# Attention with a feed-forward gate on eight cores: two PSUM banks evicted by ScalarE, a new plan of delays, buffers and tail blocks

### Which function is being tuned?

```
x: (8, 4096, 1024) float32, one (4096, 1024) element a core
xn = layernorm(x)
q, k, v = xn @ Wq.T + bq, xn @ Wk.T + bk, xn @ Wv.T + bv      # 16 heads of 64
q, k = rope(q), rope(k)
s = softmax(causal(q @ k.T / 8)) @ v @ Wo.T + bo
h = silu(xn @ w_gate.T / 127) * (xn @ w_up.T / 127)           # 3072 hidden, integer weights
g = silu(h @ w_down.T / 127)
out = x + s * g
```

### What was edited?

Of a gate fill, VectorE copies the gate bank and ScalarE the up bank; of a projection fill, VectorE copies the queries and ScalarE the keys. The plan's list of ScalarE gets both kinds of copy, ahead of exponentials. `DDELAY` goes from 7000 to 11000 and `NDELAY` from 13000 to 17000, and the assumed state at the start is moved. The first six weight buffers of the tail lie in `wqk`, free after the last projection, and the first context tile in `lnx`. Gate or up blocks of the tail's first tile, one at a time and at most four, may be put between the last fills; they go to the SS banks. ScalarE runs one Tanh on a single column ahead of attention.

```
-DDELAY = 7000
-NDELAY = 13000
+DDELAY = 11000
+NDELAY = 17000
...
-        rope_end = {(w, 0, tt): (0 if tt < 3 else 4000) for w in "QK" for tt in range(NROPED)}
-        fill_end, fill_free, tanh_end, cev_end = {}, 0, {}, {}
+        rope_end = {(w, 0, tt): (0, 0, 1500, 6200)[tt] for w in "QK" for tt in range(NROPED)}
+        fill_end, fill_free, tanh_end, cev_end = {}, 2800, {}, {}
...
-        dve = 4000
+        dve = 6200
...
             if act <= now:
-                if tanhs and copied[tanhs[0]] + to_act <= now and (ne > s or copied[tanhs[0]] + LATE <= now):
+                if ups and fill_end[ups[0]] + to_act <= now and self.fill[ups[0]][0] == "P":
+                    if P_busy["K"] < 0 or rope_end.get(("K",) + self.fill[P_busy["K"]][1:3], never) + to_act <= now:
+                        m = ups.pop(0)
+                        self.scalar.append(("K", m))
+                        act = now + 570
+                        fill_free = max(fill_free, act + 250)
...
+                elif ups and fill_end[ups[0]] + to_act <= now and len(waiting) - (ups[0] in waiting) == 0:
+                    m = ups.pop(0)
+                    self.scalar.append(("U", m))
+                    act = now + 480
+                    up_end[m] = now + 600
+                    fill_free = max(fill_free, act + 250)
+                elif tanhs and copied[tanhs[0]] + to_act <= now and (ne > s or copied[tanhs[0]] + LATE <= now):
...
-                        dve = now + {"G": 1200, "P": 1330, "V": 1200}[fk]
-                        fill_free = dve + 250
+                        dve = now + {"G": 600, "P": 670, "V": 1200}[fk]
+                        fill_free = max(fill_free, dve + 250)
...
-                elif fill_free <= now and not evicts:
+                elif fill_free <= now and not evicts and not ups:
...
+                elif s + 1 == n and self.parts < 4 and exp_end.get(n - 2 + self.parts // 2, never) + to_pe <= now and \
+                        (fill_free > now or evicts or taken < n or gates):
+                    pick = "g"
...
-        W = [wv_s[:, i * 1024:(i + 1) * 1024] for i in range(2)] + [lnx[:, i * 1024:(i + 1) * 1024] for i in range(9)]
+        W = [wqk[:, i * 1024:(i + 1) * 1024] for i in (4, 5, 0, 1, 2, 3)] + [lnx[:, i * 1024:(i + 1) * 1024] for i in range(5)]
-        ctile = [wqk[:, 0:4096], Vs[1]]
+        ctile = [lnx[:, 5120:9216], Vs[1]]
...
-        bank = F + [SS[:, i * 512:(i + 1) * 512] for i in range(4)] + C
+        bank = [SS[:, i * 512:(i + 1) * 512] for i in range(4)] + F + C
...
+                        elif what == "Z":
+                            sp.wait_ge(s_fill, 2 * k + 2)
+                            sp.wait_ge(s_conv, 16 * 6)
+                            for n in range(2, 6):
+                                load_weight(n)
...
-                        early = units == 16 * (NFILL - NPRE)
-                        if block == len(plan.blocks) - 1 and early:
-                            gate_group(0, 0)
-                        context_run(block)
-                        block += 1
+                        elif item == "g":
+                            gate_part(0, parts)
+                            parts += 1
+                        else:
+                            context_run(block)
+                            block += 1
...
+                act.activation(lnlg[:, 0:1], epsv, AF.Tanh)
...
+                    act.activation(qe[1], F[1], AF.Identity, bias=bks[:, g:g + 1]).then_inc(s_fev, 1)
...
+                    act.activation(uf, F[1], AF.Copy).then_inc(s_fev, 1)
...
-                        for f, u in zip(F, (gf, uf)):
-                            dve.tensor_copy(u, f).then_inc(s_fev, 1)
+                        dve.tensor_copy(gf, F[0]).then_inc(s_fev, 1)
...
-                            dve.tensor_scalar(qe[k], F[k], bias[:, g:g + 1], None, ALU.add).then_inc(s_fev, 1)
+                        dve.tensor_scalar(qe[0], F[0], bqs[:, g:g + 1], None, ALU.add).then_inc(s_fev, 1)
```

More of the change, by code:

```diff
@@ L129, in _rehearse @@
         step_end, group_done, taken = {}, {}, 0
-        rope_end = {(w, 0, tt): (0 if tt < 3 else 4000) for w in "QK" for tt in range(NROPED)}
-        fill_end, fill_free, tanh_end, cev_end = {}, 0, {}, {}
-        self.items, self.scalar, self.vector = {}, [], []
+        rope_end = {(w, 0, tt): (0, 0, 1500, 6200)[tt] for w in "QK" for tt in range(NROPED)}
+        fill_end, fill_free, tanh_end, cev_end = {}, 2800, {}, {}
+        self.items, self.scalar, self.vector, self.parts = {}, [], [], 0
         self.rope_at = {}
@@ L146, in _rehearse @@
         job, op = None, 0
-        copied, waiting = {}, []
+        copied, waiting, ups, up_end, key_end = {}, [], [], {}, {}
         P_busy = {"Q": -1, "K": -1}
@@ L153, in _rehearse @@
             if act <= now:
-                if tanhs and copied[tanhs[0]] + to_act <= now and (ne > s or copied[tanhs[0]] + LATE <= now):
+                if ups and fill_end[ups[0]] + to_act <= now and self.fill[ups[0]][0] == "P":
[4 more added lines that the diff above has]
+                        fill_free = max(fill_free, act + 250)
+                        P_busy["K"] = m
+                        key_end[self.fill[m][1:3]] = now + 690
+                        jobs.append((self.first[self.fill[m][1:3]], "K") + self.fill[m][1:3])
+                elif ups and fill_end[ups[0]] + to_act <= now and len(waiting) - (ups[0] in waiting) == 0:
[5 more added lines that the diff above has]
+                elif tanhs and copied[tanhs[0]] + to_act <= now and (ne > s or copied[tanhs[0]] + LATE <= now):
                     m = tanhs.pop(0)
@@ L180, in _rehearse @@
                         ok = fill_end[m] + to_dve <= now and \
-                            all(b < 0 or rope_end.get((w,) + self.fill[b][1:3], never) <= now for w, b in P_busy.items())
+                            (P_busy["Q"] < 0 or rope_end.get(("Q",) + self.fill[P_busy["Q"]][1:3], never) <= now)
                     else:
@@ L211, in _rehearse @@
                         if fk == "P":
-                            for w in "QK":
-                                jobs.append((self.first[g, tt], w, g, tt))
-                                P_busy[w] = m
+                            jobs.append((self.first[g, tt], "Q", g, tt))
+                            P_busy["Q"] = m
                 else:
@@ L223, in _rehearse @@
                                 continue
-                            if w == "U" and tanh_end[a] + to_dve > now:
+                            if w == "U" and max(tanh_end[a], up_end[a]) + to_dve > now:
+                                continue
+                            if w == "K" and key_end.get((a, b), 0) + to_dve > now:
                                 continue
@@ L310, in _rehearse @@
                     now_ = now
-                if pick == "s":
+                if pick == "g":
+                    self.items.setdefault(s, []).append("g")
+                    pe = now_ + 190 + 8 * unit
+                    self.parts += 1
+                elif pick == "s":
                     s += 1
@@ L351, in _rehearse @@
                             self.stored.setdefault(s + 1, []).append(("X", m))
+                        if cur == ("P", NG - 1, nIT - 1, 0):
+                            self.stored.setdefault(s + 1, []).append(("Z", m))
                         if cur[2] == nIT - 1:
@@ L354, in _rehearse @@
                         evicts.append(m)
+                        if cur[0] in "GP":
+                            ups.append(m)
                         cur = None
@@ L574, in load_context @@
                     if t == 0:
-                        pool.wait_ge(s_fill, 2 * NFILL)
+                        pool.wait_ge(s_hb, NGATE)
+                        for i in range(2):
+                            pool.wait_ge(s_hst[i], 16 * len(range(i, NGATE, 2)))
                     elif t == 1:
@@ L685, in _ @@
                             sp.wait_ge(s_conv, 16 * NW)
-                            for n in range(2, 6):
+                            for n in range(6, 10):
                                 load_weight(n)
@@ L690, in _ @@
                                 sp.wait_ge(s_hst[i], 16 * len(range(i, NGATE, 2)))
-                            for n in range(6, NW):
+                            for n in range(10, NW):
                                 load_weight(n)
@@ L792, in group_bank @@
                 def group_bank(n):
-                    if n < 2:
+                    if n < 4:
+                        pe.wait_ge(s_exp, NSTEP - 1 + n // 2)
+                    elif n < 6:
                         pe.wait_ge(s_fev, 2 * (NFILL - NPRE))
-                    elif n < 6:
-                        pe.wait_ge(s_exp, NSTEP)
                     elif n < 8:
@@ L810, in group_bank, with gate_part @@
                     return bank[n % 8]
[L812 to L821, removed]
+                def gate_part(t, k):
+                    n = NB * t + k
```

(53 more changed lines are left out.)

### What does the profiler show before the change?

One profiled execution on the slowest core, in us unless ns is written; L12 is line 12 of the kernel. 1 busy time (PEld: TensorE's weight loads), 2 busy tenths in 40 slices (PEclk: granted clock), 3 DMA queues, 4 the chain that ended last, 5 costly groups with the idle time before them and its releaser, 6 DMA issues.

```text
span 2192.1 us, 54738 instructions; the slowest of 8 cores (2174.3 to 2192.1 us)
## 1 busy us (share of the span) xinstructions
PE 2124.6 (97%) x20736; PEld 1020.5 (47%) x20736; DVE 1099.9 (50%) x2281; ACT 1256.1 (57%) x1442; POOL 100.7 (5%) x196
## 2 busy tenths in 40 slices
PE   4999999999999999999999999998999999999998
PEld 2644444555444455444455544433444444444443
DVE  5875575465566656566656567644123223223222
ACT  5787877878778878888877888873011010110110
POOL 0000000000000000000000000000001001000000
PEclk9999999999999999999999999999999999999999
DMA  9533133031412402212111201223876676675672
GB/s 263 139 58 67 36 61 74 25 63 45 77 41 55 81 16 62 64 33 53 48 24 33 58 24 46 63 56 119 276 250 189 210 250 184 215 249 186 213 212 91
DMA packets 137821, 236.16 MB, mean 108 GB/s; under 512 B 38752, under 2 KB 66016, under 8 KB 134752
## 3 DMA queue, kind: packets, MB, share of 16 engines
q1 hardware_dynamic: 118272, 165.04, 24.5%
q0 software_dynamic: 19296, 67.65, 13.7%
HBM read 217.16 MB, written 52.69 MB: 123 GB/s over the span
## 4 chain that ended last, share of the span: by engine, by line
PE 91%; DMA 4%; DVE 2%; issue 1%; ACT 0%; SPq 0%; DVEq 0%; ACTq 0%
PE FF L722 34%; PE CC L825 16%; PE SS L872 11%; PE FF L906 7%; PE SS L906 7%; PE SS L818 5%; PE FF L818 3%; PE CC L818 2%; PE SS L919 2%; PE CC L919 2%; PE CC L722 1%; DMA dns<-nrm 1%; DMA lnx<-wsc 1%; DMA rcu<-rec_d 1%; DMA PR<-x 1%
## 5 line engine op out<-in xcount | busy, mean ns | idle before, releaser
L973 ACT ACTIVATE PR<-SS 128x1024 bf16<-128x1024 f32 (+1 forms) x1088 | 1036.0, 997 | 238.2 <-PE SS L872 231.9
L722 PE MATMUL FF<-xnT,lnx 64*128 64x512 bf16 x4096 | 512.6, 377 | 12.7 <-DVE lnx L1090 8.1
L872 PE MATMUL SS<-QK 64*128 64x512 bf16 (+3 forms) x2304 | 380.8, 361 | 1.2 <-ACT PR L973 1.2
L722 PEld LDWEIGHTS FF<-xnT,lnx 64*128 64x128 bf16 x4096 | 208.5, 94 | 247.3 <-issue 64.1
L825 PE MATMUL CC<-PR,VT 128*32 128x512 bf16 (+3 forms) x4608 | 273.3, 361 | 0.0
L1090 DVE COPY lnx<-FF 128x512 f32<-128x512 f32 x256 | 164.8, 686 | 182.7 <-PE FF L722 182.0
L722 PE MATMUL FF<-xnT,wqk 64*128 64x512 bf16 x1824 | 230.6, 378 | 5.2 <-DVE VT L1077 2.5
L1009 ACT ACTIVATE rsc<-FF 128x512 bf16<-128x512 f32 x32 | 17.4, 594 | 379.2 <-PE FF L906 379.2
L906 PE MATMUL FF<-lnx,QK 128*128 128x512 bf16 x624 | 185.6, 379 | 3.1 <-DMA lnx<-wsc 3.1
L825 PEld LDWEIGHTS CC<-PR,VT 128*32 128x32 bf16 x4608 | 143.9, 97 | 94.4
L1211 DVE TENSOR_TENSOR PR<-SS,PR 128x512 f32<-128x512 f32 x32 | 22.0, 687 | 328.9 <-PE SS L919 328.9
(11 more groups left out here) (116 smaller groups left out, 1803.5 us busy)
## 6 DMA issues: line engine op xcount, KB each, us to landing
lnx<-wsc SPq DMA_DIRECT2D x261, 256.0 KB, 3.7
rcu<-rec_d SPq DMA_DIRECT2D x64, 256.0 KB
hid_d<-lnx SPq DMA_DIRECT2D x128, 128.0 KB, 4.5
QK<-hid_d SPq DMA_DIRECT2D x8, 2048.0 KB, 10.5
wqk<-wsc SPq DMA_DIRECT2D x59, 256.0 KB, 3.4
VT<-x POOLq DMA_DIRECT2D x22, 512.0 KB, 9.4
wsc<-wf_l POOLq DMA_DIRECT2D x40, 256.0 KB, 5.3
out<-VT POOLq DMA_DIRECT2D x40, 256.0 KB, 4.0
```

The costliest lines, as they stand in the source:

```text
L722: return pe.matmul(out, w[r], x[r], start=start, stop=stop, skip_group_check=True, tile_position=(64 * h, 0))
L872: mm = pe.matmul(Sl[s % 2][:, h * 512 + off:h * 512 + off + w], Ks[g % 2][64 * h:64 * h + 64, j * 128:(j + 1) * 128], q[64 * h:64 * h + 64 ...
L973: act.activation(P3[s % NP][:, :, 0:w], Sl3[s % 2][:, :, 0:w], AF.Exp, scale=0.125).then_inc(s_exp, 1)
```

### How long did it take before?

| | |
|---|---|
| median of 3 runs | 2189.7 us |
| profiled execution, its own time | 2193.8 us |
| its span (slowest core) | 2192.1 us |
| spans of the 8 cores | 2174.3 to 2192.1 us |
| TensorE busy | 2124.6 us (97%) |
| VectorE busy | 1099.9 us (50%) |
| ScalarE busy | 1256.1 us (57%) |

### What did the forecast say?

TensorE was taken to bound the kernel where the change acts; gains of 4 + 6 + 2 + 2 = 14 us took 2189.7 to 2176 us, 0.6% faster, with 2160 to 2194 us expected in 8 of 10 cases.

### Did it help?

New time over old: 1.0032, so close to no change.

| | before | after |
|---|---|---|
| median of the timed runs | 2187.9 us (10 runs) | 2195.6 us (10 runs) |
| ratio, 95% interval | | 1.0032, 1.0021 to 1.0043 |
| profiled execution, its own time | 2193.8 us | 2194.3 us |
| spans of the 8 cores | 2174.3 to 2192.1, median 2184.9 us | 2182.6 to 2192.8, median 2190.0 us |
| TensorE's last fill ends (8 cores, median) | 1496.3 to 1513.9, 1505.8 us | 1485.5 to 1493.4, 1490.8 us |

The change makes the kernel slower by 0.3%. In most sets of runs some had the cores of one or both dies at a lower granted clock and took longer, and the ratios leave those runs out while the medians in us keep them (by more than 1 us it matters once: the ScalarE copies alone, further down, give 2199.6 us over all six runs and 2196.2 over the other four).

What follows compares the result with a forecast made beforehand.

Steps and rivals of the forecast that it cites:

- In the middle I count nothing: Middle of attention: TensorE busy 299.6 of 300 us, so evictions off its path free nothing; 0 us counted.
- 88% was forecast: ScalarE over about 1,380 us: 185 more activations, an estimated 110 us, lift it from 80% to 88% busy, under TensorE.
- Gaps at the end of attention, 4 and 6 us, and 2 us at its start: 1412 to 1441 us: win 4; 1493 to 1521: 6 of 7.7, by blocks in gaps, halved copy waits; first fills' plan: 2.
- the cause given for the 4: 1412 to 1441 us: VectorE stood for a late denominator load; the longer planned delay should win about half, 4 us.
- The tail's only term: Tail: TensorE waits 3.1 us for weights; six buffers loaded earlier win about 2 us.
- The other side named: ScalarE copies between exponentials delay each by 0.6 us; a third of 185 score steps wait; 37 us lost, 2213 us.

### Why was the prediction wrong?

The forecast was 14 us faster, 2176 us; the kernel became 7.6 us slower, 2195.6 against 2187.9 us. The main cause is the order of transfers at the end of attention. TensorE's fills, the projection and gate work between the score steps, end 15 us sooner (medians of the cores, as the next two numbers), but the store of the last context tile starts only 2.3 us sooner, and SyncE issues the next weights and the first hidden tile behind that store. Meanwhile GpSimd's 5.5 MB for later, released by TensorE's eighth tail block, start 12 us sooner and are on their way first. The hidden tile lands after 25 to 28 us instead of 12.5 to 17, and TensorE stands idle. With that release moved from the eighth block to the twelfth, the changed kernel took 2186.2 us; with SyncE's loads also put ahead of the last context store, 2180.9 us. The kernel before, timed beside these two, took 2190.3 us, so with both edits the change is 0.4% faster, 9 us of the 14 forecast. The other way round, the kernel before with the release moved from the eighth block to the fourth became 0.36% slower, with nothing of the change in it.

Step by step:

- **"In the middle I count nothing": held.** From 900 to 1200 us TensorE was busy 299.6 us before and 299.7 after, although VectorE fell from 185.8 to 162.3 and ScalarE rose from 240.5 to 255.7 (85% busy, where 88% was forecast). Over the longer stretch from 250 to 1380 us TensorE's waits fell from 5.4 to 0.7 us, a small gain that the forecast left out.
- **Gaps at the end of attention, 4 and 6 us, and 2 us at its start: held in size, not in the cause given for the 4.** TensorE's waits in fills for VectorE's copies fell from 13.2 us to none on core 7, and the stretch 1412 to 1441 went from 24.4 busy us at a clock of 0.89 to 29.0 at 1.00. TensorE's attention work on core 7, the slowest, ended at 1515.9 us before and 1500.9 after, one tail block included; by the median of the cores 1508.1 and 1499.3. From 40 to 250 us it was busy 201.0 us before and 203.5 after. With ScalarE's copies alone and the old delays the fills ended as early, so the shorter eviction and not the longer planned delay made the shift. The delay did what it was for: VectorE's waits for denominators on core 7 were 14.5 us before, 19.4 with the copies alone and 0.7 with the whole change. But with the copies alone they cost TensorE at most the 3.7 us that it waited for VectorE's copies.
- **The tail's only term, "the tail waits 3.1 us for weights; six buffers loaded earlier win about 2": this step failed.** It took the rest of the tail as a fixed stretch that begins sooner if attention ends sooner, and so put at nothing what the sooner end does to the transfers between attention and the down projection (the seam). The first eleven weights were there, but TensorE stopped 6.9 us for the twelfth and 10.3 us for the hidden tile. The term itself is not shown either: on core 7 the waits for weights inside the down projection went from 4.2 us to none, but the late hidden tile had given these weights time, and with GpSimd's release moved to the twelfth block they were 3.6 to 8.1 us over the cores, where the kernel before had 3.2 to 7.6. From the end of attention's work to the down projection core 7 took 29.3 us before, for 16 blocks of 1.73 us, 27.7 us; after, 47.7 us for 15 blocks, 25.9 us. Waits and low clock went from 1.6 to 21.8 us. The prediction did not ask what SyncE and GpSimd issue there, which event releases each, and whether those events move with TensorE. One did (the eighth block: GpSimd starts 12 us sooner), one hardly did (the last group's denominators, reciprocals, normalization and store: 2.3 us sooner).
- **The sum of core 7:** attention 15.0 us sooner, the seam 18.4 us longer, the rest of the tail 2.7 us shorter (646.9 to 644.2), in all 0.7 us longer, 2192.1 to 2192.8. Median core against median core the down projection begins 8.3 us later.
- **The other side named, ScalarE's copies holding up exponentials by 37 us of waits: did not happen.** TensorE's waits for exponentials ahead of score steps are 5.8 us in all on core 7, against 1.2. But the copies did move the order: the last score step ends at a median of 1495.0 us after and 1485.2 before, 1493.6 with the copies alone. Fills went ahead and scores fell back, so the last group's chain, which hid behind the last fills, came out into the open: the last context store was issued 9.4 us after the last fill on core 7 before, 23.2 us after.

The Trainium skill, DMA: Bandwidth & Descriptors, section Issuing engines are not separate DMA queues, says that transfers started by ScalarE, SyncE and GpSimd run on the same 16 engines and interleave. The traces agree: in the 36 us of the seam GpSimd's queue took 52.6% of the engines and SyncE's 39.5%, and a 2 MB tile that took 12.5 us with SyncE first took 28.2 us with GpSimd first. The same page of the Trainium skill, DMA: Bandwidth & Descriptors, section Queues, rings and completion order, says that each engine takes turns between its queues packet by packet; that fits a tile being slowed and not stopped, but no run here shows the turns themselves.

What stays open: with SyncE's loads moved alone the hidden tile was issued 1.8 to 3.1 us ahead of GpSimd's transfers and still took 19.4 to 31.7 us, where the kernel before with a lead of 2.7 to 3.6 us needed 12.5 to 17.4. And with both edits one wait is left in the seam, for VectorE's normalization of the last group, 2.6 to 6.9 us over the cores; a kernel that spares it wasn't tried.

### What carries over to other kernels?

When an engine on the critical path reaches a change of stage sooner, list the transfers that the next stage needs, the event that releases each and its place in its queue: events that move with the engine and events that don't will change places. Put what is needed next ahead of stores that nobody waits for yet, and hold back what is needed later by an event of the stage that uses it. A faster part that shows no gain in the total should be looked for at the next seam before it is taken back: here two edits of order turned 0.3% slower into 0.4% faster.

### What did the runs show of the hardware that was not expected?

- One 2 MB transfer took 10.8 to 14.0 us or 24.2 to 28.2 us, by whether another queue's 5.5 MB were issued 4 us behind it or 5 to 11 us ahead of it. Between these it was less regular: 12.5 to 17.4 us and 19.4 to 31.7 us in two kernels in which that queue came 2 to 4 us behind it, 17.6 to 30.6 us where it came 3 to 4 us ahead.
- After the idle time of the seam TensorE came back at the lower of its two clock levels, 1.2 instead of 2.4 GHz. On core 7 after, the granted clock was 0.50 from 1526.8 to 1528.0 us, right behind the 6.9 us wait, and 0.77 on average between 1520 and 1550 us; the eight matmuls right behind that wait took 3.2 us where eight at full clock take 1.9. An idle microsecond here cost more than itself.
